# Key order by neighbouring slots, shared clearing, new values ahead of the loop and a two-tile tail

## The edit

The key order inside a batch becomes offset first and slot second, so that each copied offset writes 11 neighbouring columns, and the load of the values is cut into eight transfers by offset. ScalarE clears the keys of the third group, and computes the mask distances earlier; two activations of a dummy column stand where the Sqrt and Exp tables are first needed. Query transposes move behind the keys, and the new values of groups 0 to 4 are placed ahead of the loop, with only the last in it. The tail handles tiles (0, 1), (2, 3), (4, 5), 6 and 7 in five steps: `project`, `add_attention`, `adapter_in` and `pick_adapter` once per step, `adapter_out` and `last_out` still once per tile. The steps of pairs start at iterations 6, 10 and 14; the rest follows the loop.

```diff
-    v["distance"] = (k // 8 * BLK + 2 * (k % 8) + c // HK)[None] - (p % T)[:, None]
+    v["distance"] = (k % NSLOT * BLK + 2 * (k // NSLOT) + c // HK)[None] - (p % T)[:, None]
...
-        QT_BANK = [5, 2]
-        T1_BANK = [3, 0, 4, 1]
-        VNEW_BANK = [(6, 7), (6, 7), (3, 0), (6, 7), (6, 7), (3, 4)]
+        QT_BANK = T1_BANK = [3, 0, 4, 1]
+        VNEW_BANK = [(5, 2), (6, 7)] * RT
...
+        STEPS = [(0, 1), (2, 3), (4, 5), (6,), (7,)]
+        STEP_OF = [0, 0, 1, 1, 2, 2, 3, 4]
+        SUM_BANK = [TAIL_BANK, TAIL_BANK, TAIL_BANK, S_BANK[0], S_BANK[2]]
+        ADAPTER_BANK = [TAIL_BANK, TAIL_BANK, TAIL_BANK, S_BANK[1], S_BANK[3]]
...
         def t1_dst(k):
-            at = HK * (k % 2) + k // 2
-            return KT[:, :, at:at + 8 * (NSLOT - 1) + 1:8]
+            at = HK * (k % 2) + NSLOT * (k // 2)
+            return KT[:, :, at:at + NSLOT]
...
             def values_in(q):
-                sp.dma_start(V2[q][0:HK, :, :],
-                             v_home[8 * NSLOT * q:8 * NSLOT * (q + 1), :]
-                             .rearrange("(b s) (o n) -> (s o) b n", s=NSLOT, n=256)).then_inc(s_v2[q], 16)
+                for o in range(8):
+                    sp.dma_start(V2[q][NSLOT * o:NSLOT * o + NSLOT, :, :],
+                                 v_home[8 * NSLOT * q:8 * NSLOT * (q + 1), 256 * o:256 * o + 256]
+                                 .rearrange("(b s) n -> s b n", s=NSLOT)).then_inc(s_v2[q], 16)
...
             pool.wait_ge(a_keep, RT)
-            for j in range(RT):
+            for j in range(RT - 1):
                 pool.wait_ge(s_k[j], 16)
                 dst, raw, flags = clear_args(kz, kraw, j)
                 for g in range(G):
                     pool.tensor_tensor(dst[:, g, :, :], raw[:, g, :, :], flags[:, g, :, :], ALU.mult).then_inc(g_zk, 1)
-            pool.wait_ge(g_zk, G * RT)
+            pool.wait_ge(g_zk, G * (RT - 1))
             for j in range(RT):
+                if j == RT - 1:
+                    pool.wait_ge(a_zk, BLK)
...
+            nc.scalar.activation(idle[:, 0:1], eps[:, 0:1], ACT.Sqrt).then_inc(a_tables, 1)
...
+            def distances(tiles):
+                for n in tiles:
+                    nc.scalar.activation(tile_masks[:, n, :], B_("distance"), ACT.Square, bias=mid[:, 3, n:n + 1])\
+                        .then_inc(a_dist, 1)
+
+            def clear_last_keys(offsets):
+                j, r = RT - 1, RP[RT - 1]
+                raw = kraw[0:r, j, :].rearrange("p (g o d) -> p g o d", g=G, o=BLK)
+                for o in offsets:
+                    nc.scalar.activation(kz[0:r, j, 128 * o:128 * o + 128].rearrange("p (g d) -> p g d", g=G),
+                                         raw[:, :, o, :], ACT.Copy, scale=keep[0:r, j, o:o + 1]).then_inc(a_zk, 1)
...
+            act.wait_ge(g_mid, 1)
+            distances(range(0, 6))
             squares(0)
...
-            squares(1)
-            root(0)
-            act.wait_ge(g_mid, 1)
-            for n in range(NT):
-                nc.scalar.activation(tile_masks[:, n, :], B_("distance"), ACT.Square, bias=mid[:, 3, n:n + 1])\
-                    .then_inc(a_dist, 1)
+            distances(range(6, NT))
             act.wait_ge(a_dist, NT)
             for h in range(2):
                 half_tiles = tile_masks[:, 4 * h:4 * h + 4, :]
                 nc.scalar.activation(half_tiles, half_tiles, ACT.Relu, bias=edge[:, 0:1], scale=STEEP)\
                     .then_inc(a_mask, 1)
+            squares(1)
+            root(0)
+            act.wait_ge(a_keep, RT)
+            act.wait_ge(s_k[RT - 1], 16)
+            clear_last_keys(range(0, 6))
+            squares(2)
+            clear_last_keys(range(6, BLK))
             root(1)
-            squares(2)
             squares(3)
...
-            keys_out(2)
-            keys_out(3)
-            queries_out(0)
-            queries_out(1)
-            keys_out(4)
-            keys_out(5)
-            keys_out(6)
-            queries_out(2)
-            queries_out(3)
-            keys_out(7)
-            for n in range(4, NT):
+            for k in range(2, BLK // 2):
+                keys_out(k)
+            nc.scalar.activation(idle[:, 1:2], eps[:, 0:1], ACT.Exp).then_inc(a_tables, 1)
+            for n in range(NT):
                 queries_out(n)
...
-            for m in range(4):
-                add_new_values(m)
+            for m in range(5):
+                add_new_values(m, range(2))
...
-            for u in range(B // 2 + 4):
+            for u in range(B // 2 + 1):
                 if u < B // 2:
                     largest(2 * u)
-                if 1 <= u < B // 2 + 1:
+                if 2 <= u < B // 2 + 1:
                     normalise(2 * u - 1)
                 if u < B // 2:
                     largest(2 * u + 1)
                     normalise(2 * u)
                 if u == 0:
-                    add_new_values(4)
-                    add_new_values(5)
-                if u == 1:
+                    add_new_values(5, range(0, 1))
+                    normalise(1)
+                    add_new_values(5, range(1, 2))
+                if u == 3:
                     add_diagonal()
-                if u >= 4 and u % 2 == 0:
-                    add_attention((u - 4) // 2)
-                if u >= 5 and u % 2 == 1:
-                    last_out((u - 5) // 2)
-                if u >= 4 and u % 2 == 0:
-                    pick_adapter((u - 4) // 2)
+                if u % 4 == 2 and 6 <= u < 16:
+                    add_attention((u - 6) // 4)
+                if u % 4 == 3 and 6 <= u < 16:
+                    pick_adapter((u - 7) // 4)
+                if u % 4 < 2 and 8 <= u < 16:
+                    last_out(2 * ((u - 8) // 4) + u % 4)
+            last_out(4)
+            add_attention(3)
+            pick_adapter(3)
+            last_out(5)
+            add_attention(4)
+            last_out(6)
+            pick_adapter(4)
+            last_out(7)
...
             pe.wait_ge(a_zv, 2)
-            pe.wait_ge(g_zk, G * RT)
+            pe.wait_ge(g_zk, G * (RT - 1))
+            pe.wait_ge(a_zk, BLK)
             keys(0)
             pe.wait_ge(v_rope, 4)
             keys(1)
             keys(2)
             keys(3)
-            queries(0)
-            queries(1)
+            pe.wait_ge(v_rope, 6)
+            new_values(0)
             keys(4)
             keys(5)
             pe.wait_ge(v_rope, NT)
-            new_values(0)
+            new_values(1)
             keys(6)
-            queries(2)
-            queries(3)
             pe.wait_ge(v_vadd, 2)
-            new_values(1)
+            new_values(2)
             keys(7)
-            queries(4)
-            queries(5)
-            pe.wait_ge(a_t1, 14)
-            new_values(2)
             pe.wait_ge(v_vadd, 4)
             new_values(3)
-            queries(6)
-            queries(7)
+            for n in range(4):
+                queries(n)
+            pe.wait_ge(v_vadd, 6)
+            new_values(4)
+            for n in range(4, NT):
+                queries(n)
...
-            def project(n):
-                pe.wait_ge(a_ot, n + 1)
-                if 1 <= n < NT - 1:
-                    pe.wait_ge(v_fin, n)
+            def project(k):
+                tiles, n0 = len(STEPS[k]), STEPS[k][0]
+                pe.wait_ge(a_ot, n0 + tiles)
+                if 1 <= k < 3:
+                    pe.wait_ge(v_fin, n0)
+                if k >= 3:
+                    pe.wait_ge(v_max, 2 * B)
                 for c in range(2):
                     for h in range(2):
-                        last = M(tail_bank(n)[:, 128 * c:128 * c + 128], woT[:, h, 128 * c:128 * c + 128], oT[:, h, :],
+                        last = M(bank[SUM_BANK[k]][:, 128 * tiles * c:128 * tiles * (c + 1)],
+                                 woT[:, h, 128 * c:128 * c + 128], oT[:, h, places(k), :],
                                  start=(h == 0), stop=(h == 1))
                 last.then_inc(p_y, 1)
 
-            def adapter_in(n):
-                pe.wait_ge(v_x3, n + 1)
+            def adapter_in(k):
+                pe.wait_ge(v_x3, k + 1)
                 for c in range(2):
-                    last = M(adapter_bank(n)[:, 256:384], abT[:, 128 * c:128 * c + 128], x3T[:, c, :],
-                             start=(c == 0), stop=(c == 1))
+                    last = M(bank[ADAPTER_BANK[k]][:, 0:128 * len(STEPS[k])], abT[:, 128 * c:128 * c + 128],
+                             x3T[:, c, places(k), :], start=(c == 0), stop=(c == 1))
                 last.then_inc(p_xa, 1)
 
             def adapter_out(n):
-                if n < NT - 1:
-                    pe.wait_ge(v_xam, n + 1)
+                if n < 6:
+                    pe.wait_ge(v_xam, STEP_OF[n] + 1)
+                    if n % 2 == 1:
+                        pe.wait_ge(v_fin, n)
                 for c in range(2):
-                    M(tail_bank(n)[:, 0:256], x3T[:, c, :], w3T[:, c, :], start=(c == 0), stop=False)
```

(110 more changed lines are left out.)

## The program it belongs to

```python
x = x + mix0(x)                       # 32x32 weights by subject, plus a bias
x = x + mix1(x)                       # 32x32 weights by condition
# paged attention: 8 query heads, 4 key heads of 32, blocks of 16 tokens, window 128
q, k, v = x @ Wq.T, x @ Wk.T, x @ Wv.T
q, k = rope(rms(q)), rope(rms(k))
k_blocks[blk, :, off, :] = k          # the new tokens go into their blocks
v_blocks[blk, :, off, :] = v
k_all, v_all = k_blocks[block_tables], v_blocks[block_tables]
p = softmax(where(allowed, q @ k_all.T * 256 ** -0.5, -inf))
x = x + (p @ v_all) @ Wo.T
x = x + (x @ W.T + (x @ A[idx].T) @ Bm[idx].T * scalings[idx])
```

## Where the time went without the edit

| what | before |
|---|---|
| device time, median of 3 runs (range) | 150.24 us (148.77 to 150.63) |
| the profiled execution's own time | 150.76 us |
| its span in the trace | 148.9 us |
| busy: TensorE / VectorE / ScalarE / GpSimd | 121.9 / 83.9 / 89.3 / 70.5 us |
| granted TensorE clock, 85.37 to 94.47 us | 0.50 |
| granted TensorE clock, 98.04 to the end | 1.00 |
| first scores matmul / first weighing matmul | 72.90 / 83.39 us |

### One profiled run, no edit

One profiled execution on the slowest core, in us unless ns is written; L12 is line 12 of the kernel. 1 busy time (PEld: TensorE's weight loads), 2 busy tenths in 40 slices (PEclk: granted clock), 3 DMA queues, 4 the chain that ended last, 5 costly groups with the idle time before them and its releaser, 6 DMA issues.

```text
span 148.9 us, 4303 instructions
## 1 busy us (share of the span) xinstructions
PE 121.9 (82%) x1686; PEld 92.5 (62%) x1686; DVE 83.9 (56%) x334; ACT 89.3 (60%) x247; POOL 70.5 (47%) x125
## 2 busy tenths in 40 slices
PE   0009899989999789899853879999999999997873
PEld 0009845465999646477642657777777777775661
DVE  0798198795199599933986124355555555552121
ACT  0303627877269939956649585386868686866210
POOL 2377778460099999940026244053535353535000
PEclk9999999999999999999998555799999999999999
DMA  2497099999540265502588863780101010000000
GB/s 68 99 306 248 13 260 268 332 253 257 191 143 0 55 139 117 151 0 84 200 233 238 194 224 88 161 162 20 41 1 40 4 37 4 35 4 35 4 35 35
DMA packets 13187, 17.81 MB, mean 120 GB/s; under 512 B 5616, under 2 KB 11600, under 8 KB 12112
## 3 DMA queue, kind: packets, MB, share of 16 engines
q1 hardware_dynamic: 11854, 11.42, 28.4%
q0 software_dynamic: 1056, 5.90, 14.0%
q10 hardware_dynamic: 258, 0.23, 0.5%
HBM read 12.17 MB, written 3.93 MB: 108 GB/s over the span
## 4 chain that ended last, share of the span: by engine, by line
PE 54%; DVE 16%; DMA 12%; ACT 8%; issue 5%; POOL 3%; SPq 0%; DVEq 0%; ACTq 0%
PE bank L1089 7%; PE bank L888 6%; DMA vraw<-v_home 6%; PE bank L1060 6%; PE bank L1077 6%; PE bank L1117 5%; PE bank L921 5%; PE bank L1109 4%; POOL kz L488 3%; DMA v_home<-kraw 3%; PE bank L1102 3%; PE bank L968 2%; DMA ca<-in_const_a 2%; PE bank L1119 2%; DVE bank L788 2%
## 5 line engine op out<-in xcount | busy, mean ns | idle before, releaser
L488 POOL TENSOR_SCALAR kz<-kz,rinv 128x176 f32<-128x176 f32 x64 | 25.7, 414 | 45.9 <-DVE rinv L825 45.8
L626 ACT ACTIVATE kz<-kz,nmax 128x176 f32<-128x176 f32 x64 | 27.5, 430 | 15.8 <-DVE nmax L850 15.6
L850 DVE CUSTOM_DVE_ANT_0 kz<-bank,masks 128x176 f32<-128x176 f32 x64 | 18.9, 333 | 13.7 <-PE bank L1060 13.7
L611 ACT ACTIVATE scratch<-bank 88x1024 f32<-88x1024 f32 x16 | 16.1, 1006 | 3.6 <-PE bank L1077 3.6
L1077 PE MATMUL bank<-cb,kz 64*88 64x64 f32 x256 | 11.7, 238 | 6.4 <-POOL kz L488 6.4
L476 POOL TENSOR_TENSOR kz<-kraw,keep 112x512 f32<-112x512 f32 (+1 forms) x12 | 12.1, 1047 | 8.3 <-ACT keep L561 8.3
L1077 PEld LDWEIGHTS bank<-cb,kz 64*88 64x88 f32 x256 | 9.1, 132 | 10.9 <-POOL kz L488 10.8
L589 ACT ACTIVATE KT<-bank 128x352 f32<-128x352 f32 x16 | 11.7, 834 | 5.9 <-PE bank L1015 5.5
L1060 PE MATMUL bank<-KT,scratch 32*64 32x176 f32 x256 | 14.5, 344 | 0.6 <-DVE kraw L809 0.6
L482 POOL TENSOR_TENSOR kraw<-vraw,keep 112x512 f32<-112x512 f32 (+1 forms) x12 | 12.1, 1051 | 0.1
L626 ACT ACTIVATION_READ_ACCUMULATOR kz<-kz,nmax 128x1 f32 x64 | 11.9, 187 | 0.0
(11 more groups left out here) (154 smaller groups left out, 238.2 us busy)
## 6 DMA issues: line engine op xcount, KB each, us to landing
vraw<-v_home SPq DMA_DIRECT2D x3, 704.0 KB
v_home<-kraw SPq DMA_DIRECT2D x2, 896.0 KB, 5.0
masks<-tile_masks SPq DMA_DIRECT2D x16, 88.0 KB, 2.2
xs<-in_x SPq DMA_DIRECT2D x2, 512.0 KB, 5.3
v_home<-kraw SPq DMA_DIRECT2D x1, 1024.0 KB, 10.9
out_dram<-xs SPq DMA_DIRECT2D x8, 128.0 KB, 1.7
kz<-v_home SPq DMA_DIRECT2D x1, 704.0 KB
wqkvT<-in_wqkvT SPq DMA_DIRECT2D x1, 512.0 KB, 5.8
```

Source lines behind the costliest of these rows:

```text
L488: pool.tensor_scalar(P[:, b % NP, g, :], P[:, b % NP, g, :], rinv[:, b, g:g + 1], 1.0, ALU.mult, ALU.mult).then_inc(g_norm, 1)
L611: nc.scalar.activation(PT[0:HK, u % 2, :, :], wide[0:HK, :, :], ACT.Copy).then_inc(a_pt, 1)
L626: nc.scalar.activation(P[:, b % NP, g, :], P[:, b % NP, g, :], ACT.Exp, bias=nmax[:, b, g:g + 1], scale=-1.0, accum_out=rsum[:, b, g:g + 1 ...
L850: V.tensor_tensor_reduce(P[:, b % NP, g, :], bank[S_BANK[(2 * b + g) % 4]][:, 0:NKEY], masks[:, b, :], 1.0, BIG, ALU.add, ALU.min, nmax[:, ...
```

## Expected

TensorE was taken to set the pace, nearly always busy before the loop and 7.20 of 7.44 us per two iterations in it. Gains of 1.3 + 1.5 + 0.8 = 3.6 us gave 146.6 us, range 143.4 to 149.6.

## Measured

The kernel now needs 3.1% less time.

| what | before | after |
|---|---|---|
| device time, median of 10 runs (range) | 150.59 us (148.77 to 151.24) | 148.21 us (145.28 to 149.70) |
| ratio of the runs compared, 95% interval | | 0.9692 (0.9629 to 0.9754) |
| the profiled execution's own time / its span | 150.76 / 148.9 us | 148.92 / 147.1 us |
| mean granted TensorE clock in it | 0.954 | 0.930 |
| first scores / first weighing matmul | 72.90 / 83.39 us | 72.87 / 81.35 us |

The kernel is faster, by 1.6% in the medians and by 3.1% in the ratio. What the low clock costs is measured in the experiments; why it differs from run to run was not found.

A forecast was written before the change was run, and what follows sets the result against it.

The forecast's parts named there:

- The opening: From TensorE's first key transposes into the loop's second iteration: starts some 1.3 us earlier altogether.
- the wait for the cleared keys: TensorE's 1.7 us wait before its first key transposes: 1.0 us gained, as ScalarE takes a third of the clearing.
- additions: VectorE's first iterations: one of two additions of 2.5 us in all moves ahead of the loop, 1.2 us less there.
- matmuls moved ahead: TensorE before the loop: the moved new values' matmuls, about 1 us, go ahead of the first scores.
- New values ahead of the loop: Before the loop: 1.2 us less VectorE work in its first iterations, against about 1 us of matmuls before first scores.
- Neighbouring slots: Copies of turned keys, 834 ns each, should shorten; TensorE's work per pair of offsets is about as long, nothing counted.
- the value load in time: Load of the values, 9.38 us: starts earlier and, cut into eight, should still land in time.
- The tail: Output steps for two tiles: 0.5 us saved per two tiles, 1.5 us over three pairs, plus 0.8 us at the end.
- the forecast's two rates: TensorE in the tail: about 0.27 us for one 256-column instruction, against 0.15 us for 128 columns.
- the way to the other side: Small value transfers land late, TensorE idles longer at its lower clock, deferred tail lengthens the end: 152 us; slower 0.07.

## Review

### Why the prediction was right, and where its terms were off

The forecast was 146.6 us by a gain of 3.6 us; the ratio of 0.9692 on 150.59 us is 4.6 us, the medians differ by 2.4 us. The main cause of the gain is the loop's opening: from the first key transpose to the first weighing 30.52 us became 28.43, and with the old tail put back that 2.1 us remained (147.99 us, ratio 0.9835). The second is the two-tile tail, 1.64 us from iteration 6 to the end. Against them stands the clock in the first iterations, from the first weighing to iteration 6, which the profiled run did 1.86 us slower. So in the median the whole change (148.21 us) is no faster than the change with the old tail. That the forecast lies between the two measured gains is in part luck: its opening was too small, its tail too large, and the loss to the clock was not in the sum.

- *The opening, forecast at 1.3 us, was 2.1 us; mis-sized.* Its terms were 1.0 us of the wait for the cleared keys and 1.2 us of additions, less 1 us of matmuls moved ahead, which is 1.2 us. The step "I put 1.0 us of that wait as gained" held: the wait fell from 1.70 to 0.69 us, and from ScalarE's first copy of turned x to the first key transpose it was 21.48 to 21.49 us in the traces of five kernels with the new front, against 22.51 to 22.52 us in three with the old one. Yet the key transposes began at 52.92 us, against 52.87. The early load of the Sqrt table, which the forecast left out, put 0.39 us on the path, and 0.70 us were lost earlier, around 64 matmuls of a channel mix whose code is unchanged. They took 6.52 us in this run, 5.75 before, and 5.44 in a kernel that equals the changed one up to there; whether the change has a part in that is not shown. Counted from the load of the Sin table, behind these matmuls, the first weighing came 2.74 us sooner, twice the forecast. The clearing on ScalarE was not run alone.
- *New values ahead of the loop, forecast at 1.2 us less VectorE time at the price of 1 us of matmuls, were worth 1.69 us.* With those of group 4 back in the first iteration the opening took 30.12 us in place of 28.43. The matmuls ahead of the loop cost 0.10 us, not 1: from the first key transpose to the first scores it was 19.95 us with them there and 19.85 us without.
- *Neighbouring slots counted as nothing, and the value load in time: the trace agrees, and neither was run alone.* The copies of turned keys fell from 834 to 478 ns and ScalarE waited for TensorE instead; the load left the chain of waits (DMA 12% to 2%).
- *The tail, forecast at 1.5 us over three pairs and 0.8 us at the end, gave 1.64 us in all; mis-sized.* By the forecast's two rates, 0.27 us against twice 0.15, the twelve instructions of a pair would save 0.36 us and not 0.5. Four settled iterations, which hold one pair, fell by 0.71 us. Two such rounds are 1.42 of the 1.64 us, so the third pair and the end, forecast at 0.5 and 0.8 us, gave about 0.2 together. From iteration 6 on TensorE's busy time fell by only 0.39 us (42.36 to 41.97), as one tile's adapter work more lies there than before; the other 1.25 us are idle time.
- *The sum left out the clock, which stood only in the way to the other side.* The tail's first step moved from iteration 4 to 6. With iterations 4 and 5 bare, the first iterations of the profiled run took 19.25 us at a granted clock of 0.52, against 17.39 at 0.68, and the tail put alone on the old kernel won nothing (ratio 0.9992). With spare matmuls in iterations 4 and 5 it was 17.86 us at 0.68, and with spare matmuls in iterations 1 to 5 13.57 us at 1.00. With spare matmuls in both kernels and the clock at 0.998, in one profiled run of each, the change was worth 4.28 us (146.97 to 142.69 us). Without them, runs at a mean clock of 0.964 to 0.965 took 148.70 to 148.86 us before and 145.28 and 146.17 us after. The low stretch differs between runs of one kernel: the changed one had mean clocks from 0.930 to 0.976 and 149.7 to 145.3 us. What decides that from run to run was not found.

The Trainium skill's page "TensorE: Matmul & The Clock Gate", section "Part 1: The HAM clock gate", says that a gate sets the array's clock by how busy it has lately been, with two rates, 1.2 and 2.4 GHz; the traces agree, with a granted clock of 0.50 after the opening's gaps and 1.00 when the gaps were filled.

### What to carry to other kernels

When work is moved out of iterations that have idle gaps, look at the granted clock there before counting the gain: cheaper matmuls later were paid back by a longer low stretch earlier, and the tail alone came out at a ratio of 0.9992. At the start of a pipelined loop look for one-off work in the middle of the serial chain, here four additions of 2.48 us ahead of the next pair's largest scores. To judge two versions apart from the clock, fill the gaps of both and compare stretches that begin and end at the same instructions, in traces at the same granted clock: runs of the changed kernel with its gaps filled still ranged from 142.69 to 146.85 us.

### What was not expected of the hardware

Matmuls whose results nobody reads made the kernel faster: ten of 256 columns in iterations 1 to 5 took the profiled span from 147.1 to 140.9 us, and the mean granted clock from 0.930 to 0.998. Six of them late, in iterations 4 and 5 alone, did not keep the clock from falling, but it rose again sooner (0.68 over the first iterations, in place of 0.52).
